# Mixed attention: the values of two neighbouring chunks issued together, nine lumps per step in place of seventeen

## The chip, the cores and the metric

The kernel runs on one core of one Trainium2 chip. The metric is the time of the whole program on the device in microseconds (us), lower is better.

## The reference

A pre-norm decoder layer for `x` of 8 x 512 x 256: latent attention, then a mixture of causal self-attention and cross-attention, then a routed feed-forward stage. The change touches only the middle part, whose core is this:

```python
q, k, v = _heads(x @ Wq + bq), _heads(x @ Wk + bk), _heads(x @ Wv + bv)
att = jnp.einsum('bhqd,bhkd->bhqk', q, k) * scale
att = jnp.where(causal[None, None], att, -jnp.inf)
y = jnp.einsum('bhqk,bhkd->bhqd', jax.nn.softmax(att, axis=-1), v)
qc = _heads(x @ Wcq + bcq)
kc = _heads(cross_input @ Wck + bck)
vc = _heads(cross_input @ Wcv + bcv)
attc = jnp.einsum('bhqd,bhkd->bhqk', qc, kc) * scale
y = y + jnp.einsum('bhqk,bhkd->bhqd', jax.nn.softmax(attc, axis=-1), vc)
```

There are 8 batches and 16 heads of width 16, 512 queries, 512 own keys and 1601 keys of the context.

## The kernel before

`mixed_attention` takes four heads at a time: 8 batches x 4 quads make 32 steps (`STEPS`). In a step the keys are cut into 17 chunks (`CH`): chunks 0 to 3 are self-attention (128 keys each; chunk c covers only queries from 128c on), chunks 4 to 16 are cross-attention (128 keys, the last 65).

For each chunk TensorE (PE) issues, in an order written out by hand:

- `scores(it, c, 0)` and `scores(it, c, 1)`, here S(c,0) and S(c,1): two matmuls each, side by side on the two halves of the array's rows (contraction over 49 rows), into one of the two buffers of `d_pS`. ScalarE (ACT) then takes the exponential of each (`d_prob`, L1372). S(c,j) waits until the exponential of S(c-1,j) is done.
- `values`, here V(c): four heads side by side, each on 32 of the array's columns (contraction over 128 rows), 128 to 512 queries wide, accumulated in `d_pY` (L1469). V(c-1) is issued in chunk c; V(16) in chunk 0 of the next step.
- the jobs that find the row maxima of the *next* step: one matmul each into `d_pM`, a ring of three buffers (`RING`). VectorE (DVE) reads each: `read`, L1304 for a plain maximum, L1284 for a masked one, L1309 for a "leap". A "rise" job is read by ACT instead (L1365). Job n waits until job n-3 has been read. Besides maxima the ring carries the transposes of maxima ("turn") and of the output sums ("sums").

A chunk's jobs stand in three places: `BEFORE` (between S(c,0) and S(c,1)), `BETWEEN` (after S(c,1), ahead of the values) and `AFTER` (behind the values). For chunks 8 and 9 these are: before 8 two self maxima, between 8 one plain, after 8 one self of 384 columns; before 9 a cross and a rise, between 9 a leap, after 9 one self of 384 columns. Chunks 10 and 11 have jobs of the same kinds up to the leap of 11. Below, "the job after 7" is the one of `AFTER[7]`. PE takes everything in program order, so a matmul that waits holds all that stand behind it.

Probabilities have three chunk slots. Copies of the finished sums `d_pY` to `d_y` are ACT's (L1356), after chunk 4's exponentials for self and after chunk 0's of the next step for cross.

Of the kernel before, what the change touches and what calls it, by code (L numbers as in the profile page):

```python
# [17 lines left out]
TT = S // P  # L18
# [8 lines left out]
CH = TT + CT  # L27
# [43 lines left out]
def at_least(engine, sem, value):  # L71

    if not isinstance(value, int) or value > 0:
        engine.wait_ge(sem, value)
# [1001 lines left out]
def mixed_attention(nc, g):  # L1076
# [5 lines left out]
    with ExitStack() as ctx:  # L1082
# [33 lines left out]
        STEPS = B * QUADS  # L1116
# [66 lines left out]
        def chunk(c):  # L1183

            if c < TT:
                return 0, c, c * P, P
            return 1, c - TT, 0, P if c < CH - 1 else LAST

        def prob_slot(it, c):

            return (it * CH + c) % K
# [159 lines left out]
        def _(act):  # L1351
# [6 lines left out]
            def positive_part(number):  # L1358

                x = rises[number]  # L1360
                act.wait_ge(job_done, number + 1)
                if x >= RISES:
                    (_, t, j, a), at = jobs[rise_jobs[x - RISES]]
                    act.wait_ge(job_read, reads[place[("leap", t, j, a), at]] + 1)
                nc.scalar.activation(rise[:, x % RISES, :], pM[:, number % RING, :], ACT.Relu).then_inc(risen, 1)  # L1365

            for it in range(STEPS):
                for c in range(CH):
                    _, _, lo, n = chunk(c)
                    for j in range(2):  # L1370
                        act.wait_ge(st_done, (it * CH + c) * 2 + j + 1)
                        nc.scalar.activation(prob[0:n, prob_slot(it, c), 2 * j:2 * j + 2, lo:S], pS[0:n, j, :, lo:S], ACT.Exp,  # L1372
                                             scale=HW ** -0.5).then_inc(exp_done, 1)
                        if j == 0:
                            for number in before[it, c]:
                                if number in rises:
                                    positive_part(number)
                    if c == 0 and it > 0:
                        copy_sums(it - 1, 1)
                    if c == TT:  # L1380
                        copy_sums(it, 0)
# [3 lines left out]
        def _(pe):  # L1385
# [57 lines left out]
            def scores(it, c, j):  # L1443
                cross, b, lo, n = chunk(c)
                k = it % K
                keys, qry = (kc, qc) if cross else (ks, qs)
                if b == 0 and j == 0:
                    pe.wait_ge((cross_row if cross else self_row)[k], (it // K + 1) * 32)
                at_least(pe, exp_done, (it * CH + c) * 2 + j - 1)
                for a in range(2):  # L1450
                    last = nc.tensor.matmul(pS[0:n, j, a, lo:S], keys[k][half(a, PARTS + 1), j, b * P:b * P + n],  # L1451
                                            qry[k][half(a, PARTS + 1), j, lo:S], start=True, stop=bool(cross))
                if not cross:
                    for s in range(2):
                        for a in range(2):
                            last = nc.tensor.matmul(pS[:, j, a, lo:lo + P], g["id_half"][half(a, 64), s, :],
                                                    g["mask_t_half"][half(a, 64), s, :], start=False, stop=s == 1)
                last.then_inc(st_done, 1)

            def values(it, c):  # L1460
                cross, j, lo, n = chunk(c)
                k = it % K
                if c == 0:
                    pe.wait_ge(in_v[k], (it // K + 1) * 32)
                if j == 0:
                    at_least(pe, y_ready, 2 * it + cross)
                pe.wait_ge(exp_done, (it * CH + c) * 2 + 2)
                for h in range(4):
                    last = nc.tensor.matmul(pY[32 * h:32 * h + 32, lo:S], v[k][0:n, c, 32 * h:32 * h + 32],  # L1469
                                            prob[0:n, prob_slot(it, c), h, lo:S], start=j == 0, stop=c in (TT - 1, CH - 1))  # L1470
                last.then_inc(pv_done, 1)
# [3 lines left out]
            for it in range(STEPS):  # L1475
                for c in range(CH):
                    scores(it, c, 0)
                    for number in before[it, c]:
                        make(number)
                    scores(it, c, 1)  # L1480
                    for number in between[it, c]:
                        make(number)
                    if c > 0:
                        values(it, c - 1)
                    elif it > 0:
                        values(it - 1, CH - 1)
                    for number in after[it, c]:
                        make(number)
            values(STEPS - 1, CH - 1)
            for number in closing:  # L1490
                make(number)

# [513 lines left out]
def decoder_layer(nc, i):  # L2006
    with ExitStack() as ctx:
# [25 lines left out]
        with ExitStack() as early:  # L2033
# [14 lines left out]
            latent_attention(nc, g)  # L2048
            cross_stage(nc, g, i)
        mixed_attention(nc, g)  # L2050
        late = Resources(nc, ctx)
        g["wi"] = [late.sb(f"wi_{k}", [P, DC, FI], F32) for k in range(WEIGHT_SLOTS)]
# [29 lines left out]
```

## Time and profile before

| | |
|---|---|
| median of 3 runs | 3011.9 us (3008.43 to 3014.19) |
| profiled execution, its own time | 3025.87 us |
| its span, mean granted TensorE clock | 3024.1 us, 0.941 |
| PE busy | 2720.6 us (90%) |
| DVE busy | 2113.6 us (70%) |
| ACT busy | 1571.7 us (52%) |
| mixed attention in the trace | 1208.7 to 2633.2 us |

Busy time is the time in which an engine had at least one instruction running. PE's matmuls are pipelined and their ends are modelled, so the starts of its matmuls say more than its busy share.

### The profile page before, as it was taken

Reading aid. Unit: us, or ns where it says so; the run is one execution under the profiler, and the core shown is the slowest. Engines: PE = TensorE matmul, PEld = TensorE weight load, DVE = VectorE, ACT = ScalarE, POOL = GpSimd, SP = SyncE. Lnnn points to the kernel's source line nnn. Section 1 sums busy time; section 2 is a strip of 40 time slices with the busy share of each in tenths; the row PEclk is TensorE's granted clock in tenths of the full one; section 3 lists DMA queues with packets and bytes.
Section 4 is the critical chain, followed back from the end, with each engine's and each line's share of the span. In section 5 each row is a group of like instructions: output and inputs, shape, how many; then the busy total and the mean of one; then the engine's idle time right before and its main releaser. Section 6 shows DMA issues by size and latency. Waiting matters only on the chain. (4 is left out here: it accounts for less than half of the span.)

```text
span 3024.1 us, 48205 instructions
## 1 busy us (share of the span) xinstructions
PE 2720.6 (90%) x17186; PEld 1579.1 (52%) x17186; DVE 2113.6 (70%) x5569; ACT 1571.7 (52%) x2098; POOL 677.8 (22%) x729
## 2 busy tenths in 40 slices
PE   6979999998888986999999999999999999765597
PEld 5756666665656663444444444444444444354487
DVE  5758888887354456788888888888888878367353
ACT  1424444443122220678778877877877877610232
POOL 0017777777000001000000000000000000015222
PEclk8989999999899995799999999999999999975799
DMA  5874444442789977334433433442443342042143
GB/s 196 301 240 134 133 133 134 133 133 88 234 298 303 306 271 184 79 72 92 98 69 78 98 79 71 95 94 67 83 98 74 73 97 51 15 131 73 52 126 63
DMA packets 276610, 389.21 MB, mean 129 GB/s; under 512 B 50605, under 2 KB 166667, under 8 KB 272176
## 3 DMA queue, kind: packets, MB, share of 16 engines
q1 hardware_dynamic: 258544, 358.11, 44.1%
q0 software_dynamic: 8640, 11.58, 1.8%
q10 hardware_dynamic: 9216, 16.78, 1.5%
q8 instruction: 125, 2.05, 0.3%
q14 instruction: 85, 0.70, 0.1%
HBM read 225.33 MB, written 164.86 MB: 129 GB/s over the span
## 5 line engine op out<-in xcount | busy, mean ns | idle before, releaser
L1372 ACT ACTIVATE d_prob<-d_pS 128x1024 f32<-128x1024 f32 (+4 forms) x1088 | 1001.9, 955 | 372.4 <-PE d_pS L1451 191.9
L1304 DVE TENSOR_REDUCE d_part<-d_pM 128x1 f32<-128x512 f32 x1040 | 674.4, 685 | 78.7 <-PE d_pM L1422 58.6
L1469 PE MATMUL d_pY<-d_prob,d_v 128*32 128x512 f32 (+4 forms) x4352 | 548.3, 576 | 0.6 <-ACT d_prob L1372 0.6
L1422 PE MATMUL d_pM<-d_kc,d_qc 48*128 48x512 f32 x1288 | 531.6, 470 | 7.8 <-DMA d_kc<-c1h 5.0
L1451 PE MATMUL d_pS<-d_qc,d_kc 49*128 49x512 f32 (+1 forms) x1664 | 491.4, 450 | 13.6 <-ACT d_prob L1372 13.6
L1422 PEld LDWEIGHTS d_pM<-d_kc,d_qc 48*128 48x128 f32 x1288 | 231.8, 191 | 231.6 <-DVE d_part L1304 116.9
L708 ACT ACTIVATE b_prob<-b_pS 128x1024 f32<-128x1024 f32 (+3 forms) x256 | 180.2, 705 | 310.3 <-PE b_pS L761 308.4
L675 DVE RECIPROCAL b_rec<-b_pY 128x128 f32<-128x128 f32 x256 | 242.9, 952 | 75.8 <-PE b_pY L780 75.8
L1284 DVE CUSTOM_DVE_ANT_0 d_larger<-d_pM,d_future 128x384 f32<-128x384 f32 (+3 forms) x512 | 228.1, 488 | 91.1 <-PE d_pM L1410 44.4
L1451 PEld LDWEIGHTS d_pS<-d_qc,d_kc 49*128 49x128 f32 (+1 forms) x1664 | 228.3, 184 | 66.6 <-ACT d_prob L1372 55.1
L655 DVE CUSTOM_DVE_ANT_0 b_masked<-b_pM,b_future 128x128 f32<-128x128 f32 (+3 forms) x512 | 223.6, 460 | 29.4 <-PE b_pM L742 22.5
L1265 POOL TENSOR_TENSOR d_z<-d_z,d_mean 128x256 f32<-128x256 f32 x32 | 23.5, 735 | 840.0 <-DVEq L1338 840.0
L1256 POOL TENSOR_TENSOR d_kd<-d_kc 128x1024 fp32r<-128x1024 f32 x31 | 73.8, 2381 | 506.5 <-DMA d_kc<-c1h 506.5
L760 PE MATMUL b_pS<-b_q,b_k 128*128 128x512 f32 (+3 forms) x512 | 181.9, 356 | 0.0
L1309 DVE CUSTOM_DVE_ANT_0 d_larger<-d_pM,d_rise 128x512 f32<-128x512 f32 x248 | 170.4, 687 | 5.1 <-PE d_pM L1422 1.4
L771 PE MATMUL b_pY<-b_prob,b_v 128*64 128x512 f32 (+3 forms) x1024 | 166.3, 445 | 1.3 <-POOL b_prob L611 1.3
L761 PE MATMUL b_pS<-b_q,b_k 97*128 97x512 f32 (+3 forms) x512 | 166.3, 326 | 0.0
L611 POOL TENSOR_SCALAR_AFFINE_SELECT b_prob<-b_prob 128x256 f32<-128x256 f32 x256 | 104.2, 407 | 256.7 <-ACT b_prob L708 256.3
L1469 PEld LDWEIGHTS d_pY<-d_prob,d_v 128*32 128x32 f32 (+1 forms) x4352 | 86.1, 108 | 138.6 <-issue 116.1
L1365 ACT ACTIVATE d_rise<-d_pM 128x512 f32<-128x512 f32 x248 | 148.4, 598 | 0.2 <-PE d_pM L1416 0.2
L760 PEld LDWEIGHTS b_pS<-b_q,b_k 128*128 128x128 f32 x512 | 97.9, 191 | 75.8 <-issue 74.3
L622 POOL TENSOR_TENSOR b_acc<-b_acc,b_prob 128x512 f32<-128x512 f32 (+1 forms) x128 | 128.8, 1006 | 10.7
(258 smaller groups left out, 4630.4 us busy)
## 6 DMA issues: line engine op xcount, KB each, us to landing
b_q<-q0h SPq DMA_DIRECT2D x128, 256.0 KB, 4.2
d_v<-v SPq DMA_DIRECT2D x32, 1024.0 KB
d_kc<-c1h SPq DMA_DIRECT2D x128, 200.2 KB, 6.9
v<-c_vx SPq DMA_DIRECT2D x32, 768.0 KB
q0h<-a_qh SPq DMA_DIRECT2D x16, 1024.0 KB, 4.5
q0l<-a_ql SPq DMA_DIRECT2D x16, 1024.0 KB, 7.5
b_q<-q0l SPq DMA_DIRECT2D x64, 256.0 KB, 4.1
z<-b_z ACTq DMA_DIRECT2D x64, 256.0 KB, 2.0
```

What stands on the lines that cost most here:

```text
L655: return nc.vector.tensor_tensor_reduce(masked[:, slot, lo:hi], pM[:, slot, lo:hi], future[:, S - w:S], -1.0, FAR, ALU.add, ALU.min, out)
L675: nc.vector.reciprocal(rec[k % 2][:, part], pY[:, 1, part]).then_inc(rec_done, 1)
L708: nc.scalar.activation(prob[k % 2][:, j, :, P * j:S], pS[:, j % 2, :, P * j:S], ACT.Exp, scale=HD ** -0.5).then_inc(exp_done, 1)
L760: nc.tensor.matmul(out, k1[b][:, P * j:P * (j + 1)], q1[k][:, h, P * j:S], start=True, stop=False)
L761: last = nc.tensor.matmul(out, k2[b][:, P * j:P * (j + 1)], q2[k][:, h, P * j:S], start=False, stop=True)
L1284: return nc.vector.tensor_tensor_reduce(larger[:, slot, lo:hi], pM[:, slot, lo:hi], future[:, S - w:S], -1.0, FAR, ALU.add, ALU.min, out)
L1304: nc.vector.tensor_reduce(part[k][:, c, n:n + 1], pM[:, slot, :], AX.X, ALU.max, negate=True).then_inc(job_read, 1)
L1309: nc.vector.tensor_tensor_reduce(larger[:, slot, :], pM[:, slot, :], rise[:, x % RISES, :], -1.0, FAR, ALU.add, ALU.min, part[k][:, c, 1:2 ...
L1372: nc.scalar.activation(prob[0:n, prob_slot(it, c), 2 * j:2 * j + 2, lo:S], pS[0:n, j, :, lo:S], ACT.Exp, scale=HW ** -0.5).then_inc(exp_do ...
L1422: nc.tensor.matmul(pM[:, slot, :], qc[k][half(a, PARTS), j, t * P:(t + 1) * P], kc[k][half(a, PARTS), j, n * S:(n + 1) * S], start=True, s ...
L1451: last = nc.tensor.matmul(pS[0:n, j, a, lo:S], keys[k][half(a, PARTS + 1), j, b * P:b * P + n], qry[k][half(a, PARTS + 1), j, lo:S], start ...
L1469: last = nc.tensor.matmul(pY[32 * h:32 * h + 32, lo:S], v[k][0:n, c, 32 * h:32 * h + 32], prob[0:n, prob_slot(it, c), h, lo:S], start=j == ...
```

## The change

Values are no longer issued one chunk at a time. A table says at which chunk which values are issued: nothing at odd places between, and two chunks' values at once at the others. V(4) stays alone in chunk 5, V(15) and V(16) come in chunk 0 of the next step. The numbers of scores, exponentials, jobs and value matmuls are what they were.

```diff
+        LUMPS = {0: (CH - 2, CH - 1), 2: (0, 1), 4: (2, 3), 5: (4,)}
+        LUMPS.update({c + 2: (c, c + 1) for c in range(TT + 1, CH - 2, 2)})
...
-                    if c > 0:
-                        values(it, c - 1)
-                    elif it > 0:
-                        values(it - 1, CH - 1)
+                    if c > 0 or it > 0:
+                        for m in LUMPS.get(c, ()):
+                            values(it if c > 0 else it - 1, m)
...
-            values(STEPS - 1, CH - 1)
+            for m in LUMPS[0]:
+                values(STEPS - 1, m)
```

The lumps are at chunks 0, 2, 4, 7, 9, 11, 13 and 15 (two each) and at 5 (one). So a step has eight pairs of chunks, (16, 0), (1, 2), (3, 4), (6, 7), (8, 9), (10, 11), (12, 13) and (14, 15), each with no values in its first chunk and two in its second.

On PE, chunks 8 and 9 of the first step, from S(8,0) to V(8). `d_qc,d_kc` into `d_pS` are scores, `d_pM` jobs, `d_pY` values. Before:

```order
L1451 MATMUL d_pS<-d_qc,d_kc 128x512 x2
L1410 MATMUL d_pM<-d_ks,d_qs 128x512 x2
L1451 MATMUL d_pS<-d_qc,d_kc 128x512 x2
L1422 MATMUL d_pM<-d_kc,d_qc 128x512
L1469 MATMUL d_pY<-d_prob,d_v 32x512 x4
L1410 MATMUL d_pM<-d_ks,d_qs 128x384
L1451 MATMUL d_pS<-d_qc,d_kc 128x512 x2
L1422 MATMUL d_pM<-d_kc,d_qc 128x512
L1416 MATMUL d_pM<-d_kd,d_qc 128x512
L1451 MATMUL d_pS<-d_qc,d_kc 128x512 x2
L1422 MATMUL d_pM<-d_kc,d_qc 128x512
L1469 MATMUL d_pY<-d_prob,d_v 32x512 x4
```

The same place in the changed kernel:

```order
L1454 MATMUL d_pS<-d_qc,d_kc 128x512 x2
L1413 MATMUL d_pM<-d_ks,d_qs 128x512 x2
L1454 MATMUL d_pS<-d_qc,d_kc 128x512 x2
L1425 MATMUL d_pM<-d_kc,d_qc 128x512
L1413 MATMUL d_pM<-d_ks,d_qs 128x384
L1454 MATMUL d_pS<-d_qc,d_kc 128x512 x2
L1425 MATMUL d_pM<-d_kc,d_qc 128x512
L1419 MATMUL d_pM<-d_kd,d_qc 128x512
L1454 MATMUL d_pS<-d_qc,d_kc 128x512 x2
L1425 MATMUL d_pM<-d_kc,d_qc 128x512
L1472 MATMUL d_pY<-d_prob,d_v 32x512 x8
```

V(7) has moved from between two jobs of chunk 8 to the end of chunk 9, in front of V(8).

On PE again, from S(16,0) to the values in chunk 0 of the second step; L1427 is the "tail" job after 16. Before:

```order
L1451 MATMUL d_pS<-d_qc,d_kc 65x512 x2
L1422 MATMUL d_pM<-d_kc,d_qc 128x512 x2
L1451 MATMUL d_pS<-d_qc,d_kc 65x512 x2
L1422 MATMUL d_pM<-d_kc,d_qc 128x512
L1469 MATMUL d_pY<-d_prob,d_v 32x512 x4
L1427 MATMUL d_pM<-d_kc,d_qc 128x66 x4
L1451 MATMUL d_pS<-d_qs,d_ks 128x512 x2
L1456 MATMUL d_pS<-mask_t_half,id_half 128x128 x4
L1422 MATMUL d_pM<-d_kc,d_qc 128x512 x2
L1451 MATMUL d_pS<-d_qs,d_ks 128x512 x2
L1456 MATMUL d_pS<-mask_t_half,id_half 128x128 x4
L1469 MATMUL d_pY<-d_prob,d_v 32x512 x4
```

In the changed kernel:

```order
L1454 MATMUL d_pS<-d_qc,d_kc 65x512 x2
L1425 MATMUL d_pM<-d_kc,d_qc 128x512 x2
L1454 MATMUL d_pS<-d_qc,d_kc 65x512 x2
L1425 MATMUL d_pM<-d_kc,d_qc 128x512
L1430 MATMUL d_pM<-d_kc,d_qc 128x66 x4
L1454 MATMUL d_pS<-d_qs,d_ks 128x512 x2
L1459 MATMUL d_pS<-mask_t_half,id_half 128x128 x4
L1425 MATMUL d_pM<-d_kc,d_qc 128x512 x2
L1454 MATMUL d_pS<-d_qs,d_ks 128x512 x2
L1459 MATMUL d_pS<-mask_t_half,id_half 128x128 x4
L1472 MATMUL d_pY<-d_prob,d_v 32x512 x8
```

V(15) has moved from ahead of the tail job to the end of chunk 0. The orders of VectorE, ScalarE, GpSimd and SyncE are unchanged.

## Rows read from the trace of the kernel before

**Rows 1.** Stretches: length, busy us (instructions) by engine, granted clock, DMA share, GB/s.

```profile
1208.70:2633.20 1424.50, 1407.01 (x10352) 633.71 (x10352) 1128.14 (x2829) 1119.58 (x1400) 111.78 (x92) 0.98 0.37 78
1120.00:1160.00 40.00, 20.77 (x74) 13.14 (x74) 16.76 (x38) 5.21 (x8) 3.43 (x2) 0.81 0.82 274
```

**Rows 2.** Costliest groups of the page: the values.

```profile
L1469 PE MATMUL d_pY<-d_prob,d_v 128*32 128x512 f32 (+4 forms) x4352 | 548.3, 576 | 0.6 <-ACT d_prob L1372 0.6
```

**Rows 3.** Timeline of PE in latent attention: start us, us, engine, line, operation.

```profile
600.74 0.39 PE L780 MATMUL b_pY<-b_prob,ones 128*64 128x128 f32 x4
600.96 0.81 PE L780 MATMUL b_pY<-b_acc,ones 128*64 128x384 f32 x4
```

**Rows 4.** Timeline of PE, chunks 8 and 9 of one step.

```profile
1813.20 0.44 PE L1410 MATMUL d_pM<-d_ks,d_qs 48*128 48x384 f32 x1
1813.21 0.67 PE L1451 MATMUL d_pS<-d_qc,d_kc 49*128 49x512 f32 x2
...
1814.33 0.48 PE L1422 MATMUL d_pM<-d_kc,d_qc 48*128 48x512 f32 x1
1814.73 1.07 PE L1469 MATMUL d_pY<-d_prob,d_v 128*32 128x512 f32 x8
1815.73 0.44 PE L1410 MATMUL d_pM<-d_ks,d_qs 48*128 48x384 f32 x1
1815.73 0.68 PE L1451 MATMUL d_pS<-d_qc,d_kc 49*128 49x512 f32 x2
1816.07 0.39 PE L1422 MATMUL d_pM<-d_kc,d_qc 48*128 48x512 f32 x1
...
1816.30 0.57 PE L1451 MATMUL d_pS<-d_qc,d_kc 49*128 49x512 f32 x2
1816.83 0.50 PE L1422 MATMUL d_pM<-d_kc,d_qc 48*128 48x512 f32 x1
1817.26 1.06 PE L1469 MATMUL d_pY<-d_prob,d_v 128*32 128x512 f32 x8
1818.25 0.44 PE L1410 MATMUL d_pM<-d_ks,d_qs 48*128 48x384 f32 x1
```

**Rows 5.** Timeline of DVE over the same chunks.

```profile
1813.68 0.56 DVE L1284 CUSTOM_DVE_ANT_0 d_larger<-d_pM,d_future 128x384 f32<-128x384 f32 x1 [0.65 <-PE d_pM L1410]
...
1815.39 0.69 DVE L1304 TENSOR_REDUCE d_part<-d_pM 128x1 f32<-128x512 f32 x1
1816.21 0.56 DVE L1284 CUSTOM_DVE_ANT_0 d_larger<-d_pM,d_future 128x384 f32<-128x384 f32 x1
...
1816.69 0.69 DVE L1304 TENSOR_REDUCE d_part<-d_pM 128x1 f32<-128x512 f32 x1
1817.36 0.69 DVE L1309 CUSTOM_DVE_ANT_0 d_larger<-d_pM,d_rise 128x512 f32<-128x512 f32 x1
...
1818.73 0.56 DVE L1284 CUSTOM_DVE_ANT_0 d_larger<-d_pM,d_future 128x384 f32<-128x384 f32 x1 [0.67 <-PE d_pM L1410]
```

**Rows 6.** Timeline of ACT over the same chunks.

```profile
1812.90 2.96 ACT L1372 ACTIVATE d_prob<-d_pS 128x1024 f32<-128x1024 f32 x3
1816.45 1.03 ACT L1372 ACTIVATE d_prob<-d_pS 128x1024 f32<-128x1024 f32 x1 [0.59 <-PE d_pS L1451]
```

**Rows 7.** Timeline of PE, from chunk 16 through chunk 2 of the next step.

```profile
1834.83 0.49 PE L1422 MATMUL d_pM<-d_kc,d_qc 48*128 48x512 f32 x1
...
1838.42 0.47 PE L1422 MATMUL d_pM<-d_kc,d_qc 48*128 48x512 f32 x1
...
1840.17 0.28 PE L1435 MATMUL d_pM<-ident,d_negm 128*16 128x128 f32 x1
...
1843.31 0.48 PE L1422 MATMUL d_pM<-d_kc,d_qc 48*128 48x512 f32 x1
...
1844.75 0.66 PE L1440 MATMUL d_pM<-ident,d_y 128*128 128x128 f32 x4
```

**Rows 8.** Timeline of DVE over the same chunks.

```profile
1835.36 2.48 DVE L1304 TENSOR_REDUCE d_part<-d_pM 128x1 f32<-128x512 f32 x4
...
1841.27 3.90 DVE L1304 TENSOR_REDUCE d_part<-d_pM 128x1 f32<-128x512 f32 x6 [0.50 <-PE d_pM L1422]
```

## The prediction

> **What bounds the kernel now.** I read first which stretch the change touches, then who waits for whom in it. In the stage [rows 1] PE shows 1407.0 us busy of 1424.5, DVE 1128.1 and ACT 1119.6. That looks like a stage bound by PE, with a fifth of the time to spare on the two others. PE's busy time is that of overlapping matmuls with modelled ends, though, so I went to the starts. The values of one chunk hold PE for 1.00 us (1814.73 to 1815.73, [rows 4]); 17 per step for 32 steps, which is what the count of records says too (4352 = 32 x 17 x 4 heads x 2 records, [rows 2]). The rest of chunk 8 and 9 isn't packed. The leap of chunk 9 is issued at 1816.83, 0.53 us behind S(9,1) at 1816.30 [rows 4], although a job behind a score can follow sooner (1815.73 to 1816.07 is 0.34). What it waits for is in [rows 5]: it is the third job behind the one of 384 columns at 1815.73, so it needs that buffer read; the read starts at 1816.21, lasts 0.56, ends 1816.77, and the leap follows 0.06 later. So in the middle of a step PE goes at the pace of DVE's reads through a ring of three, and not at its own. The pair 8 and 9, from the end of one group of values to the end of the next but one, takes 1813.20 to 1818.25 = 5.05 us.
>
> **What the change removes.** Two groups of values back to back need no change between matmuls that split the array by rows and matmuls that split it by columns. A group that is followed by another column-split one hands over after 0.22 us for 128 columns (600.74 to 600.96, [rows 3]), so 512 columns are some 0.86 us and not 1.00: 0.14 saved behind the first group. Ahead of a group, the last job's start and the group's are 0.43 us apart (1816.83 to 1817.26), where matmuls of one kind follow one another at 0.23 to 0.34 (1816.07 to 1816.30, 1815.73 to 1816.07): 0.09 to 0.20 saved. Together 0.23 to 0.34 us for each of 8 x 32 = 256 changes, 59 to 87 us, **if** PE's own work were what bounds it.
>
> The Trainium skill ("TensorEngine Tiling (Array Packing)", Key Properties) says that changing the tiling mode drains the engine; by that rule alone the sum would be the 59 to 87 us above as a gain. The trace agrees that the change of mode costs (the 0.14 and the 0.43). The skill's "TensorE: Matmul & The Clock Gate" (Part 2, Step-by-step) says against this change that matmuls keep their program order, so that nothing behind a lump can pass it.
>
> **What it moves: pairs (8, 9) and (10, 11).** Today V(7) runs at 1814.73 to 1815.73, while DVE still has jobs to read (from 1813.68 to 1816.08 without a gap, [rows 5]); V(7) costs almost nothing there. After the change it stands behind the leap of 9, and so behind all reads that the leap waits for. Take 1813.20 as the end of the lump at 7, with the job after 7 issued there as now.
>
> - DVE's reads up to that of the plain job of 8 start as before, the last at 1815.39. In [rows 8] four plain reads take 2.48, each last one 0.69, so they follow at (2.48 - 0.69)/3 = 0.60. The job after 8 is now issued early (it needs only the first self maximum of 8 read), so its read follows at 1815.99 rather than 1816.21.
> - The leap waits for that read: 1815.99 + 0.56 + 0.06 = 1816.61 (before: 1816.83). The rise of 9 ahead of it needs the plain read, 1815.39 + 0.69 + 0.06 = 1816.14, which is early enough.
> - The lump starts 0.43 later, at 1817.04, and takes 0.86 + 1.00 = 1.86: end 1818.90. Before: 1818.25. **+0.65 us.** 0.22 comes back at the leap, 0.14 in the mode change, and 1.00 is laid open.
>
> Behind the lump is queued the job after 9, and DVE waits for it: it reads the leap until about 1817.8 (issue + 0.5 + 0.69), then idles to 1818.90 + 0.48. Today that gap is 0.67 [rows 5]; it becomes about 1.6. The ring can't cover it: the next job needs only the cross of 9 read, but PE gets to it behind 1.86 us of values.
>
> ACT doesn't bind here. From S(8,0) to its exponential I take 0.72 (1815.73 to 1816.45, [rows 4, 6]); the second exponential ends 0.97 + 1.03 later ((2.96 - 1.03)/2 = 0.97), so S(9,1) could go 2.78 after S(8,0), at 1815.99, before the 1816.2 that the rise allows.
>
> Pair (10, 11) has the same jobs up to its lump: +0.65 too.
>
> **Pairs (16, 0) and (1, 2).** The second plain job of chunk 0 is at 1838.42 and chunk 0 ends 1.75 later, at 1840.17 [rows 7]. It needs the fourth read from 1835.36 on, which ends at 1837.84 [rows 8]. Without V(15) in front it goes at 1837.90; then 1.75 and 0.86 for V(15): 1840.51 against 1840.17, **+0.34**. The second plain job of chunk 2 is at 1843.31, the end at 1844.75, 1.44 later. It needs the third read from 1841.27 on: 1841.27 + 1.20 + 0.69 + 0.06 = 1843.22, so only 0.09 comes back; 1843.22 + 1.44 + 0.86 = 1845.52, **+0.77**.
>
> **The other four.** I did not carry (6, 7), (12, 13) and (14, 15) through row by row; they have full-width values and the same number of reads or a rise between two exponentials of the first chunk. I take 0.6 each, a little under (8, 9). In (3, 4) the groups are 256 and 128 columns wide, so the one laid open is about 0.43 wide by 0.22 per 128 columns, and chunk 5 with its single group can make up for it: 0. The bounds for any pair are -0.34 (all slack elsewhere, only the mode change counts) and +0.86 (nothing comes back).
>
> Sum per step: 2 x 0.65 + 0.34 + 0.77 + 3 x 0.6 + 0 = 4.21 us. Times 32: **+135 us**. The last step has no maxima for a next one; there ACT's chain takes DVE's place, and I leave it at the same amount (one step of 32). The profiled execution's own time is 3025.9 us, its span 3024.1; it would become 3161. The median of the runs shown lies 14 us lower, at 3011.9, so I predict **3147 us** there, 4.5% slower.
>
> Nothing else is added: the waits on `exp_done` ahead of a group are already met, since S(c,1) before it waited for the same exponentials; the loads of v and the copies of `d_y` wait for the same last group as before, and SP's and POOL's queues are in the same order. The copy of the cross sums in chunk 0 now waits for a lump's end, but S(1,0), whose exponential stands behind the copy, waits for it as well.
>
> **The rivals.**
>
> - *PE bound, the gain arrives* (chance 0.08). For it speaks PE's 1407 of 1424.5 us; against it the 0.06 between the read and the leap. It would give 59 to 87 us: 3012 - 73 = 2939. It decides the other way if the waits on DVE in the first chunk of a pair turn out shorter by more than 0.65 us than in my chain, that is if reads follow at under 0.5 in place of 0.60.
> - *Only ACT's chain counts* (0.10). If DVE's backlog shrank, the pair would still need S(8,0) + 2.78 to S(9,1), 0.34 to the leap, 0.43 to the lump, 1.86: 5.41 against 5.05, +0.36. In eight pairs of 32 steps that is 92 us: 3104.
> - *No change that can be measured* (0.04). The mode change saved (0.3) and the laid-open part balance; for the narrow pair (3, 4) I expect just that, for the wide ones it needs 0.65 to vanish. 3012.
> - *The granted clock falls too* (0.06). Where PE was busy for only 20.8 of 40 us the clock stood at 0.81 of full speed, against 0.98 in this stage [rows 1]. My chain leaves PE idle in short gaps only, under 0.6 us. If a tenth of the clock went, PE's 1407 us would stretch by up to 140: 3147 + 140 = 3287.
> - *The chain of reads, as worked out*: 0.72.
>
> **How the numbers follow.** The predicted time is the likeliest case's. Its own range: the eight pairs at 2.0 to 6.2 us together (worked-out pairs a third less, the unworked at 0.2; or (3, 4) at 0.4, the others near their bound of 0.86) give 64 to 198 us, 3076 to 3210. That takes in the second rival and leaves out the first, the third and the fourth, 0.18 in all, so 3075 to 3210 is my range. A measurement of this kernel can tell a change of about 0.2% (6 us) from none. Faster 0.09, within it 0.04, slower 0.87.
>
> **What the profile after would show.** Right: in chunks 8 and 9 a lump of about 1.86 us; the leap 3.4 us behind the job after 7; DVE idle some 1.6 us before the job after 9 and its busy share of the stage down from 79% to about 72%; the pair 5.7 us; the stage about 1560 us long. Other stages unchanged. Wrong: a lump of 2.0 (the change of group costs as much as the change of mode), a pair at 5.4 or below with PE's second score waiting on an exponential (the second rival), or pairs under 5.05. What would most easily make it wrong is the 0.6 that I gave to three pairs without rows.

## The result

The changed kernel takes 3335.05 us (3332.53 to 3338.24, 4 runs) against 3013.05 us (3008.43 to 3030.48, 4 runs) for the kernel before: ratio 1.105, 95% interval 1.103 to 1.108. The forecast had the sign, not the size: 3147 with a range up to 3210.

The stage as a whole and some stretches of one of its steps after the change (columns as in [rows 1]): the whole, then pair (1, 2), pair (3, 4), pairs (6, 7) to (10, 11), pair (12, 13), and, from an earlier step, pair (8, 9) at full clock.

```profile
1208.90:2945.20 1736.30, 1651.17 (x10360) 722.60 (x10360) 1114.62 (x2830) 1123.28 (x1400) 111.16 (x92) 0.88 0.30 64
1807.30:1812.65 5.35, 5.04 (x51) 2.41 (x47) 3.96 (x7) 3.30 (x5) 0.00 (x0) 1.00 0.27 65
1812.65:1817.46 4.81, 4.46 (x47) 2.55 (x43) 3.92 (x7) 2.90 (x6) 1.29 (x2) 1.00 0.43 125
...
1820.16:1827.30 7.14, 6.80 (x41) 2.69 (x37) 4.30 (x21) 5.13 (x6) 0.00 (x0) 0.81 1.03 148
1827.30:1834.97 7.67, 7.38 (x37) 2.76 (x33) 4.23 (x12) 4.26 (x5) 2.36 (x1) 0.73 0.70 170
1834.97:1842.21 7.24, 7.01 (x37) 2.54 (x33) 4.17 (x12) 4.26 (x5) 0.00 (x0) 0.76 0.00 0
1842.21:1848.74 6.53, 6.06 (x43) 2.89 (x39) 4.38 (x9) 4.75 (x6) 0.00 (x0) 1.00 0.00 1
```

```profile
1340.86:1346.54 5.68, 5.46 (x37) 2.26 (x33) 4.15 (x12) 4.26 (x5) 1.05 (x1) 1.00 0.92 221
```

The stage grew from 1424.5 to 1736.3 us, that is by 312 us, and the two profiled executions differ by as much (3025.9 and 3337.4); nothing else moved. Two things are to be seen. At full clock the pair (8, 9) takes 5.68 us, where 5.70 was forecast. And the granted clock, 0.98 in [rows 1], is now 0.88: from chunk 6 on it goes down to half in most pairs (not in (12, 13)), and the same pair then takes 7.67. A stretch at half of the full clock is called low clock below.

PE in that pair at full clock (answers to [rows 4]):

```profile
1340.86 0.44 PE L1413 MATMUL d_pM<-d_ks,d_qs 48*128 48x384 f32 x1
...
1341.96 0.50 PE L1425 MATMUL d_pM<-d_kc,d_qc 48*128 48x512 f32 x1
1342.57 0.44 PE L1413 MATMUL d_pM<-d_ks,d_qs 48*128 48x384 f32 x1
1342.65 0.58 PE L1454 MATMUL d_pS<-d_qc,d_kc 49*128 49x512 f32 x2
1343.18 0.50 PE L1425 MATMUL d_pM<-d_kc,d_qc 48*128 48x512 f32 x1
1343.78 0.49 PE L1419 MATMUL d_pM<-d_kd,d_qc 48*128 48x512 f32 x1
1343.79 0.72 PE L1454 MATMUL d_pS<-d_qc,d_kc 49*128 49x512 f32 x2
1344.26 0.50 PE L1425 MATMUL d_pM<-d_kc,d_qc 48*128 48x512 f32 x1
1344.68 1.92 PE L1472 MATMUL d_pY<-d_prob,d_v 128*32 128x512 f32 x16
1346.54 0.44 PE L1413 MATMUL d_pM<-d_ks,d_qs 48*128 48x384 f32 x1
```

DVE over the same stretch (answers to [rows 5]):

```profile
1341.34 0.56 DVE L1287 CUSTOM_DVE_ANT_0 d_larger<-d_pM,d_future 128x384 f32<-128x384 f32 x1 [1.53 <-PE d_pM L1413]
...
1343.04 0.69 DVE L1307 TENSOR_REDUCE d_part<-d_pM 128x1 f32<-128x512 f32 x1
1343.64 0.55 DVE L1287 CUSTOM_DVE_ANT_0 d_larger<-d_pM,d_future 128x384 f32<-128x384 f32 x1
...
1347.02 0.56 DVE L1287 CUSTOM_DVE_ANT_0 d_larger<-d_pM,d_future 128x384 f32<-128x384 f32 x1 [1.53 <-PE d_pM L1413]
```

PE's jobs now come 0.6 us apart, each as a read ends. Counted from the end of the lump before, at 1340.86, the plain read of chunk 8 starts at +2.18 and the 384-wide one right behind at +2.78 (forecast 2.19 and 2.79), the leap goes at +3.40 (3.41), the lump lasts 1.86, DVE's gap is 1.53 (1.6). In a pair at low clock the same rows are:

```profile
1831.01 0.50 PE L1425 MATMUL d_pM<-d_kc,d_qc 48*128 48x512 f32 x1
1831.44 3.60 PE L1472 MATMUL d_pY<-d_prob,d_v 128*32 128x512 f32 x16
1834.97 0.44 PE L1413 MATMUL d_pM<-d_ks,d_qs 48*128 48x384 f32 x1
```

```profile
1835.44 0.56 DVE L1287 CUSTOM_DVE_ANT_0 d_larger<-d_pM,d_future 128x384 f32<-128x384 f32 x1 [3.20 <-PE d_pM L1413]
```

The lump takes 3.53 us, and all of it is exposed: DVE idles 3.20.

For all pairs I took, from the starts of PE's matmuls, the time from the end of one lump to that of the next. The table is of the second to the 31st step: the last has no maxima and its pairs are shorter. In it stand the means of those pairs in which the clock was full all through (us). In the kernel before these are 27 or more for each pair. After the change they are 29 or 30 for most, but 2 for (6, 7) and 3 for (8, 9); (10, 11) and (14, 15) were never at full clock in these steps, and their figures, 5.68 and 6.11, are those of the inner lumps alone (e2, 10 each). In e6, (6, 7) has 2 as well. Single pairs of one kind lie within 0.13 us of their mean. The loss by the change (a gain has a minus) is the third column; the last four are the same difference between two kernels of the experiments below.

| pair | before | change | forecast | e4 to e3 | e5 to e6 | e7 to e8 | e9 to e10 |
|---|---|---|---|---|---|---|---|
| (1, 2) | 4.57 | +0.79 | +0.77 | +0.78 | -0.01 | -0.01 | -0.02 |
| (3, 4) and 5 | 7.37 | +0.13 | 0 | -0.09 | -0.41 | +0.02 | +0.02 |
| (6, 7) | 5.27 | +0.56 | +0.6 | +0.49 | +0.30 | +0.64 | +0.20 |
| (8, 9) | 5.04 | +0.64 | +0.65 | +0.72 | +0.37 | +0.38 | +0.03 |
| (10, 11) | 5.04 | +0.64 | +0.65 | +0.37 | +0.38 | +0.38 | +0.03 |
| (12, 13) | 5.90 | +0.64 | +0.6 | +0.35 | +0.66 | -0.19 | -0.19 |
| (14, 15) | 5.64 | +0.47 | +0.6 | +0.08 | +0.19 | -0.18 | -0.17 |
| (16, 0) | 5.35 | +0.37 | +0.34 | +0.38 | +0.09 | -0.24 | -0.23 |
| sum | 44.18 | +4.23 | +4.21 | +3.09 | +1.57 | +0.79 | -0.33 |

At full clock the change costs 4.23 us per step, or 4.23 x 32 = 135 us. The means over the same steps, pairs at low clock included, sum to 54.36 after and 44.44 before; what exceeds the full-clock sums (48.41 and 44.18) is 5.95 and 0.26 us per step, a difference of 5.69, or 182 us in 32 steps. Together that is 317 us against the 312 of the stage. The first and the last step don't follow the mean; in the first the clock was low before the change too.

### The profile page after: what moved, and what is told of

It reads as the page before. It is cut to its first block and busy times, and to the rows that moved or that the text cites. A ratio compares the mean times of both kernels' runs of the same rounds, so it can differ in the third digit from the quotient of the medians.

```text
span 3335.4 us, 48205 instructions
## 1 busy us (share of the span) xinstructions
PE 2963.2 (89%) x17186; PEld 1666.7 (50%) x17186; DVE 2099.2 (63%) x5569; ACT 1575.0 (47%) x2098; POOL 677.0 (20%) x729
## 5 line engine op out<-in xcount | busy, mean ns | idle before, releaser
L1472 PE MATMUL d_pY<-d_prob,d_v 128*32 128x512 f32 (+4 forms) x4352 | 648.0, 723 | 0.8 <-ACT d_prob L1375 0.8
L1425 PE MATMUL d_pM<-d_kc,d_qc 48*128 48x512 f32 x1288 | 583.8, 501 | 31.5 <-ACT d_prob L1375 10.7
L1454 PE MATMUL d_pS<-d_qc,d_kc 49*128 49x512 f32 (+1 forms) x1664 | 535.9, 467 | 17.5 <-ACT d_prob L1375 17.4
L1425 PEld LDWEIGHTS d_pM<-d_kc,d_qc 48*128 48x128 f32 x1288 | 239.7, 196 | 287.9 <-DVE d_part L1307 112.2
L1472 PEld LDWEIGHTS d_pY<-d_prob,d_v 128*32 128x32 f32 (+1 forms) x4352 | 132.3, 128 | 298.0 <-issue 223.5
L1454 PEld LDWEIGHTS d_pS<-d_qc,d_kc 49*128 49x128 f32 (+1 forms) x1664 | 237.6, 191 | 62.5 <-ACT d_prob L1375 41.3
L1454 PE MATMUL d_pS<-d_qs,d_ks 49*128 49x256 f32 (+3 forms) x512 | 132.9, 368 | 0.7 <-ACT d_prob L1375 0.7
```

Source lines behind the costliest of these rows:

```text
L1425: nc.tensor.matmul(pM[:, slot, :], qc[k][half(a, PARTS), j, t * P:(t + 1) * P], kc[k][half(a, PARTS), j, n * S:(n + 1) * S], start=True, s ...
```

## The experiments

All ratios are against the kernel before in the same job. "Low clock" is the time at half clock between the first values of the stage and the last.

| run | median us | ratio (95%) | low clock us |
|---|---|---|---|
| before / after | 3013.1 / 3335.1 | 1.105 | 45 / 420 |
| e1 outer lumps | 3143.9 | 1.040 (1.037 to 1.043) | 277 |
| e2 inner lumps | 3255.2 | 1.078 (1.074 to 1.082) | 352 |
| e3 after, scores twice | 3212.6 | 1.062 (1.059 to 1.066) | 14 |
| e4 before, scores twice | 3110.1 | 1.030 (1.027 to 1.033) | 0 |
| e5 before, half reads | 3002.1 | 0.994 (0.991 to 0.996) | 35 |
| e6 after, half reads | 3173.4 | 1.052 (1.048 to 1.055) | 264 |
| e7 before, and half exponentials | 2967.7 | 0.984 (0.981 to 0.987) | 1 |
| e8 after, the same | 3073.7 | 1.018 (1.016 to 1.020) | 172 |
| e9 before, all reads half | 2929.1 | 0.971 (0.968 to 0.973) | 2 |
| e10 after, the same | 2923.6 | 0.968 (0.966 to 0.970) | 7 |
| e11 after, jobs ahead of values | 3443.2 | 1.143 (1.136 to 1.150) | 632 |
| e12 before, jobs ahead of values | 3196.6 | 1.062 (1.054 to 1.070) | 115 |

**Do the lumps add up, and where does the clock fall? (e1, e2)**

```diff
-        LUMPS = {0: (CH - 2, CH - 1), 2: (0, 1), 4: (2, 3), 5: (4,)}
-        LUMPS.update({c + 2: (c, c + 1) for c in range(TT + 1, CH - 2, 2)})
+        LUMPS = {0: (CH - 2, CH - 1), 2: (0, 1), 4: (2, 3)}
+        LUMPS.update({c + 1: (c,) for c in range(TT, CH - 2)})
```

That was e1; e2 changes one line of the changed kernel:

```diff
-        LUMPS = {0: (CH - 2, CH - 1), 2: (0, 1), 4: (2, 3), 5: (4,)}
+        LUMPS = {0: (CH - 1,), CH - 1: (CH - 2,), 1: (0,), 2: (1,), 3: (2,), 4: (3,), 5: (4,)}
         LUMPS.update({c + 2: (c, c + 1) for c in range(TT + 1, CH - 2, 2)})
```

> Lumps only at chunks 0, 2 and 4 (pairs (16,0), (1,2), (3,4)); all other values one chunk at a time, as before. Theory A (two causes: values laid open behind the chain of reads, and a granted clock that falls only where several full-width lumps follow one another, from chunk 6 on): the clock of the stage stays at about 0.98, each of the three pairs costs what it costs in the changed kernel at full clock (+0.31, +0.78, +0.12 us with chunk 5), so +1.2 us in 32 steps = +39 us: ratio 1.013. Theory B (any lump brings the clock down): low clock in these pairs as well, some 3 us more per step, ratio 1.04 or more.

> Lumps only at chunks 7, 9, 11, 13 and 15; values 0 to 4, 15 and 16 one chunk at a time, as before. Theory A: chain of reads +0.3, +0.67, +0.68, +0.68 and about +0.6 = +2.9 us per step = +94 us, and nearly all of the low clock of the changed kernel (about +180 us): ratio 1.08 to 1.095, clock of the stage 0.87 to 0.89. If the two parts don't add up (sum of this and of the outer lumps against 1.105), they act on one another.

e2 came out at the lower edge of theory A (1.078, interval 1.074 to 1.082, for 1.08). For e1 theory A missed: 1.040, and not 1.013; that is theory B's figure. At full clock its three pairs cost what they should ((1, 2) 5.36, (16, 0) 5.72, as in the changed kernel), but the clock was low for 277 us, and not only in the lumped pairs, as theory B had it: (6, 7) was hit in 11 of 32 steps, (8, 9) and (10, 11) in 5 each, all in their old order. So the low clock doesn't need a run of full-width lumps, and the two parts don't add: 4.0% + 7.8% is more than 10.5%.

The stretch 1300 to 2500 us of e1, e2, e3 and e4, in this order:

```profile
1300.00:2500.00 1200.00, 1179.72 (x7932) 540.69 (x7933) 877.12 (x2203) 861.86 (x1069) 89.21 (x74) 0.89 0.36 75
```

```profile
1300.00:2500.00 1200.00, 1160.20 (x7536) 512.64 (x7534) 831.80 (x2103) 806.41 (x1018) 84.11 (x69) 0.89 0.34 71
```

```profile
1300.00:2500.00 1200.00, 1155.51 (x8987) 618.06 (x8988) 858.65 (x2162) 842.18 (x1047) 86.17 (x72) 0.99 0.35 74
```

```profile
1300.00:2500.00 1200.00, 1197.11 (x9637) 636.79 (x9634) 940.49 (x2309) 895.44 (x1121) 93.54 (x77) 1.00 0.37 79
```

**More work for TensorE, the clock back (e3, e4)**

```diff
-                for a in range(2):
+                for a in [0, 1] * (2 if cross else 1):
                     last = nc.tensor.matmul(pS[0:n, j, a, lo:S], keys[k][half(a, PARTS + 1), j, b * P:b * P + n],
```

> The changed kernel with each pair of score matmuls of the cross chunks issued twice into the same place: no result changes, TensorE has 26 more pairs of matmuls per step (0.23 us each, 6 us per step) where it mostly waits. Theory A (the clock fell because TensorE had less to do): the clock of the stage rises again towards 0.95 or more and the time falls in spite of the added work, to a ratio of 1.05 to 1.08. Rival (the clock isn't tied to how much TensorE does, or isn't what costs): the time rises by what isn't hidden, 3400 us or more, ratio above 1.105.

> The kernel before with the same doubled score matmuls. It prices the doubling alone: where TensorE waits for reads and exponentials anyway most is hidden; chunks of 2.50 us hold about 2.1 us of matmuls, so 0.46 us more per chunk is just about to fill them: +0 to +0.3 us per cross chunk, 0 to +125 us, ratio 1.00 to 1.04, clock of the stage at 1.0.

Both came out as expected, e3 by its theory A, and this is the pair that decides on the clock. The added matmuls cost the kernel before 3.0%, and make the changed kernel 122 us *faster* (3335 to 3213). Its clock is 0.99 in the rows above. With the clock full in nearly all of both, the change costs 3212.6 - 3110.1 = 102 us; the sum of the pairs, 3.09 x 32 = 99, says the same. It is less than the 135 us above, as the added matmuls lengthen some pairs of the kernel before as well: (10, 11) takes 5.54 in e4 in place of 5.04. What it is in the load on TensorE that the clock follows, e3 doesn't tell: its matmuls fill waits and add work at once.

**What do the lumps wait for? (e5 to e10)**

e5 and e6 halve the plain and the leap maxima, which leaves out half of the maxima of cross-attention:

```diff
-                    nc.vector.tensor_reduce(part[k][:, c, n:n + 1], pM[:, slot, :], AX.X, ALU.max, negate=True).then_inc(job_read, 1)
+                    nc.vector.tensor_reduce(part[k][:, c, n:n + 1], pM[:, slot, 0:S // 2], AX.X, ALU.max, negate=True).then_inc(job_read, 1)
```

The leap is halved in the same way.

> The kernel before, but VectorE reads only 256 of the 512 columns of each plain and leap maximum; what is left out is half of the row maxima of the cross-attention. If the chain of reads sets the pace in the middle of a step, the time falls until ScalarE's chain or TensorE binds: chunks 8 to 11 at 2.3 to 2.45 us in place of 2.50, in all 2960 to 3012 us (0.98 to 1.00 of before). If TensorE's own work sets the pace, nothing changes.

> The changed kernel with the same halved reads. Theory (values laid open behind reads): pairs (8,9) and (10,11) at full clock fall from 5.68 to 5.3 to 5.45 us, where the chain of the two exponentials binds, as the prediction's second rival worked out; the clock stays low in places, since TensorE does less work per time as before; 3200 to 3290 us. If reads were not what the lumps wait for, these pairs stay at 5.68.

In e6 the pairs (8, 9) and (10, 11) take 5.41 us in place of 5.68, as the theory had it; the whole kernel, 3173 us, came out below its 3200. The 5.41 is also the figure that the second rival had worked out for ACT's chain, but that is a coincidence. Between the start of the pair and the leap one plain read stands in the chain, and halved it takes 0.27 less (0.42 for 0.69). The leap is still issued as the masked read of 384 columns ends (e6, a pair that starts at 1322.27):

```profile
1324.79 0.55 DVE L1287 CUSTOM_DVE_ANT_0 d_larger<-d_pM,d_future 128x384 f32<-128x384 f32 x1
1325.40 0.49 PE L1425 MATMUL d_pM<-d_kc,d_qc 48*128 48x512 f32 x1
```

(1, 2), whose jobs are plain, loses nothing any more, and (16, 0) 0.09. e5 missed in part: (8, 9) stayed at 5.04, because there the masked reads, which were whole, pace the first chunk.

e7 and e8 halve the exponentials too (`d_prob` is filled with ones at the start, and the other half of the queries keeps old values in it, so the output is not that of the reference):

```diff
-                        nc.scalar.activation(prob[0:n, prob_slot(it, c), 2 * j:2 * j + 2, lo:S], pS[0:n, j, :, lo:S], ACT.Exp,
+                        nc.scalar.activation(prob[0:n, prob_slot(it, c), 2 * j:2 * j + 2, lo:(lo + S) // 2], pS[0:n, j, :, lo:(lo + S) // 2], ACT.Exp,
```

> The kernel before with halved reads and halved exponentials too (ScalarE takes only the first half of each chunk's queries; the rest of the probabilities are left at old values). TensorE alone should set the pace: about 2.1 to 2.25 us per full chunk, 36 to 39 us per step in place of 44.2: 2780 to 2870 us, clock at 1.0.

> The changed kernel with halved reads and halved exponentials. If TensorE alone sets the pace, the saved changes of tiling mode arrive: 0.23 to 0.34 us per pair, 59 to 87 us less than the kernel before with the same halving (ratio between the two 0.97 to 0.98), clock at 1.0. If a lump costs something of its own that the waits have hidden, it isn't faster.

Both missed: the kernel before fell by 1.6% only, and the changed one stayed 106 us slower than it. The pairs tell why: from (12, 13) to (16, 0) the change now gains 0.18 to 0.24 us each, so what these still waited for in e6 was exponentials. But (6, 7) to (10, 11) still lose, and 172 us of low clock are left. In (8, 9) halved exponentials change nothing: it takes 5.41 again, and the leap follows the same read (e8, a pair that starts at 1315.27), with ACT idle 0.62 ahead of an exponential:

```profile
1317.69 0.60 ACT L1377 ACTIVATE d_prob<-d_pS 128x512 f32<-128x512 f32 x1 [0.62 <-PE d_pS L1456]
1317.79 0.55 DVE L1288 CUSTOM_DVE_ANT_0 d_larger<-d_pM,d_future 128x384 f32<-128x384 f32 x1
1318.40 0.50 PE L1427 MATMUL d_pM<-d_kc,d_qc 48*128 48x512 f32 x1
```

What those pairs had in common was the whole masked reads. e9 and e10 halve these as well (half of the `w` columns of each masked maximum):

> The kernel before with every maximum read over half its columns (the masked ones of self-attention too, which the earlier halving left whole) and halved exponentials. With plain reads and exponentials halved the chunks stayed at 2.49 us, so TensorE's own order sets the pace before the change: no further gain, 2950 to 2970 us, chunks 8 to 11 at 2.49.

> The changed kernel with the same halving of all reads and of the exponentials. Theory (every lump's loss is a wait for a read or an exponential laid open, and the change of tiling mode is saved behind it): pairs (6,7), (8,9) and (10,11), which still lost 0.35 to 0.58 us with whole masked reads, turn to a gain of 0.1 to 0.35 us, as (16,0) did with -0.31; ratio to the kernel before with the same halving 0.975 to 1.0, depending on the low clock that is left. Rival (a lump of full-width values costs something of its own in chunks 6 to 11): these pairs still lose 0.3 us or more at full clock.

(8, 9) and (10, 11) fall to +0.03, (6, 7) to +0.20. The gain of 0.1 to 0.35 that was expected there didn't come, and what still costs in (6, 7) stays open. The clock is full in nearly all of both, and the two kernels are equal within what can be told apart: the changed one is 5.5 us faster, 0.2%. e9 missed too: chunks 8 to 11 fell from 2.52 to 2.32 us each (2.49 to 2.30 with the last step counted in), and the kernel to 2929, so what I had written of e7 (TensorE's own order paces them) was wrong, and the reading of [rows 4, 5] in the prediction right.

**The order around the lump (e11, e12)**

```diff
+                    for number in after[it, c]:
+                        make(number)
                     if c > 0 or it > 0:
                         for m in LUMPS.get(c, ()):
                             values(it if c > 0 else it - 1, m)
-                    for number in after[it, c]:
-                        make(number)
```

This is e11; e12 moves the same two lines ahead of the values of the kernel before.

> The changed kernel with the jobs of AFTER issued ahead of the values in every chunk. VectorE then has one more job to read while a lump runs. Theory: at full clock pairs (8,9) and (10,11) lose 0.1 to 0.3 us less than 0.67, since the next chunk's reads start 0.5 us sooner but the lump 0.2 to 0.3 later; with TensorE waiting less the clock is low for a shorter time: 3200 to 3320 us. If the order around the lump doesn't matter: 3335 us.

> The kernel before with the jobs of AFTER ahead of the values in every chunk, the control of the run above. TensorE's own order sets the pace, and the values would now wait for one more job: where that job's buffer is read late, chunks 5 to 13 lose up to 0.3 us each; elsewhere nothing changes: 3010 to 3090 us. A gain is possible only where VectorE's gap behind the values is what the next chunk waits for.

Both were worse than expected: 3443 and 3197 us. At full clock the pair (8, 9) takes 5.76 in e12 in place of 5.04, and 6.04 in e11 in place of 5.68. Here values wait for a job whose buffer is read late; in the kernel before that job stands behind the values, which cover the wait. In e12, chunk 8, with the values right behind:

```profile
1386.93 0.43 PE L1410 MATMUL d_pM<-d_ks,d_qs 48*128 48x384 f32 x1 [0.33 <-DVE d_negm L1284]
1387.29 1.06 PE L1469 MATMUL d_pY<-d_prob,d_v 128*32 128x512 f32 x8
```

Each of the two brought more waiting on TensorE and more low clock than the kernel that it was made from, 632 for 420 and 115 for 45 us. But the amount of waiting doesn't set the amount of low clock. The stretch 1300 to 2500 us of e12:

```profile
1300.00:2500.00 1200.00, 1102.87 (x7742) 482.68 (x7742) 853.18 (x2162) 833.76 (x1045) 87.98 (x72) 0.96 0.35 74
```

TensorE is idle for 97 us there, and for 20 in the same stretch of e1, yet the clock is 0.96 in e12 and 0.89 in e1. (Part of e1's waits lies hidden behind matmuls that last longer at half clock.) No version here that leaves no work out beats the kernel before.

## Why the prediction was wrong

- **Saved mode changes (0.23 to 0.34 us).** The 0.14 behind the first group is in the lump of 1.86. The whole arrives at most at its lower edge: once the waits are gone (16, 0) gains 0.24 and 0.23 in e8 and e10, (12, 13) 0.19, (14, 15) 0.18 and 0.17. That these gains are the mode change is likely, but nothing else was varied to show it. The 59 to 87 us never arrive, even in e10 (-0.33 us per step, 11 us in all).
- **Values laid open behind reads.** Right, step by step in (8, 9): leap, lump, gap within 0.1 us. (1, 2) and (16, 0) within 0.03. Leaving out half of the reads takes the loss away: from (1, 2) with the plain ones, from (8, 9) and (10, 11) with the masked ones. From (12, 13) to (16, 0) the rest of it goes only when the exponentials are halved as well, so there ACT's chain stands behind the reads.
- **The pairs without rows.** 1.8 guessed, 1.67 measured (0.56, 0.64, 0.47); (3, 4) with 5 cost 0.13, not 0. The sum at full clock, 4.23 for 4.21, is as near as it is by some luck, as these two misses cancel.
- **Other waits unchanged.** Nothing in the trace speaks against it.
- **The clock: this step failed.** "My chain leaves PE idle in short gaps only, under 0.6 us" was correct, and the conclusion that the clock would therefore stay was not: the sum held no term for it. I gave the fourth rival 0.06 and kept it out of the range. It happened together with the likeliest case and cost more than it: 182 us by the pairs; 420 us at half clock in place of 45. And half clock costs more after the change than before it, as a lump isn't covered by anything: with 4.2 us of the pair at half clock, (8, 9) lost 1.99 us on top.

The one step of the kernel before in which (8, 9) was at low clock for long had 3.5 us of it and lost 1.24 (6.28 for 5.04):

```profile
2438.18:2444.46 6.28, 6.28 (x37) 2.77 (x33) 4.33 (x12) 3.75 (x5) 2.36 (x1) 0.72 0.38 145
```

The rival's own price, up to 140 us for a tenth of the clock, was 42 us short where a tenth went (0.98 to 0.88). Of the signs that the prediction named, the lump, the leap, DVE's gap and the pair's 5.7 us came at full clock. The stage of about 1560 us and DVE's share of about 72% did not: they are 1736 us and 64%.

The clock page of the Trainium skill ("TensorE: Matmul & The Clock Gate", A second HAM failure mode) tells of a kernel in which short idles between groups of matmuls came often enough to make the clock go back and forth between half and full. The trace agrees: from the second step to the 31st no gap between matmuls is over 0.36 us (their ends are modelled), and the clock of the stage is 0.88. That should have weighed more among the rivals, since I had worked out the gaps myself.

## What to carry to other kernels

Ask of a block of work to be moved what it covers where it stands: TensorE showed 99% busy here, and its values covered waits for reads; saving TensorE time then saved nothing. When a forecast leaves TensorE waiting more, even in short gaps, price the clock as well, as a loss on top and not as an alternative; an exposed lump took 3.53 us in place of 1.86. And test the clock by giving TensorE harmless extra work: if the kernel gets faster, it was the clock.

## What was not expected of the hardware

The clock changed in the same place in nearly every step: (8, 9) took 7.63 to 7.74 us in every step from the fifth to the 31st, with 4.1 to 4.3 us of it at half clock, (14, 15) was hit in all 32, and (1, 2), (16, 0) and (12, 13) almost never. What in the order of one step decides the place stays open: e1 shows that it isn't the lumps alone, since unlumped chunks were hit there. Not tried was any filler that is issued only where TensorE waits.
